# Token stage: the products of cosine and sine with the decay move from VectorE to GpSimd

### Which function is being tuned?

```python
dt = jnp.exp(log_dt)                     # (256,)
w = -jnp.exp(log_w_real) + 1j * w_imag   # (256, 64)
dtA = w * dt[:, None]
K = dtA[:, :, None] * jnp.arange(512)    # (256, 64, 512)
Cm = Cc * (jnp.exp(dtA) - 1.0) / w       # (16, 256, 64)
h = 2 * jnp.einsum('chn,hnl->chl', Cm, jnp.exp(K)).real
...
h = h + attn(layernorm(h))
h = h + ffn(layernorm(h))
```

### What was edited?

GpSimd gets the two products, sine first, behind the same data; VectorE's two, and their two waits, go. GpSimd also waits until TensorE has read the slot that it writes (`sums_ready`), for which VectorE waited at the head of `middle`, as it still does. Tiles, semaphores and their counts stay as they are, and so does everything outside the token stage.

```diff
@@ gpsimd
             pool.wait_ge(positions, 3)
             nc.gpsimd.tensor_copy(pos[:], pos_i[:]).then_inc(positions, 1)
+            for k in range(CHUNKS):
+                slot = k % 2
+                if k >= 2:
+                    pool.wait_ge(sums_ready, k - 1)
+                pool.wait_ge(decay_ready, k + 1)
+                pool.wait_ge(trig_step, 3 * k + 1)
+                nc.gpsimd.tensor_tensor(e_nim[:, slot], nsin[:, slot], decay[:, k % DECAYS], ALU.mult).then_inc(e_ready, 1)
+                pool.wait_ge(trig_step, 3 * k + 3)
+                nc.gpsimd.tensor_tensor(e_re[:, slot], phase[:, slot], decay[:, k % DECAYS], ALU.mult).then_inc(e_ready, 1)
@@ vector, middle(k)
                 V.tensor_tensor(p_im[:, slot], p_t[:, 0], p_t[:, 1], ALU.subtract).then_inc(p_ready, 1)
-                dve.wait_ge(trig_step, 3 * k + 3)
-                dve.wait_ge(decay_ready, k + 1)
-                V.tensor_tensor(e_re[:, slot], phase[:, slot], decay[:, k % DECAYS], ALU.mult).then_inc(e_ready, 1)
-                V.tensor_tensor(e_nim[:, slot], nsin[:, slot], decay[:, k % DECAYS], ALU.mult).then_inc(e_ready, 1)
```

### Where does the old version spend its time?

One profiled execution on the slowest core, in us unless ns is written; L12 is line 12 of the kernel. 1 busy time (PEld: TensorE's weight loads), 2 busy tenths in 40 slices (PEclk: granted clock), 3 DMA queues, 4 the chain that ended last, 5 costly groups with the idle time before them and its releaser, 6 DMA issues. The chain is left out here.

```text
span 3462.3 us, 56467 instructions
## 1 busy us (share of the span) xinstructions
PE 3040.1 (88%) x17449; PEld 2673.8 (77%) x17449; DVE 2842.7 (82%) x3290; ACT 2362.6 (68%) x4689; POOL 1940.4 (56%) x1180
## 2 busy tenths in 40 slices
PE   2545557899999999999999999999999987599998
PEld 2534445698989888898989899898988877577776
DVE  8913789989899999999999999999999952177776
ACT  5615879888887978888887978788897720033332
POOL 0013577766766776776767676676768530024334
PEclk9766779899999999999999999999999999899999
DMA  1231762466666666666666666666666577611111
GB/s 39 62 94 63 257 232 79 157 213 241 223 223 238 238 229 217 244 220 235 231 228 240 225 239 222 228 219 237 238 222 249 203 262 280 230 39 56 61 50 56
DMA packets 234495, 650.48 MB, mean 188 GB/s; under 512 B 18784, under 2 KB 110176, under 8 KB 233568
## 3 DMA queue, kind: packets, MB, share of 16 engines
q1 hardware_dynamic: 234208, 646.98, 53.2%
HBM read 590.03 MB, written 56.89 MB: 187 GB/s over the span
## 5 line engine op out<-in xcount | busy, mean ns | idle before, releaser
L832 POOL TENSOR_TENSOR la_y<-la_y,la_z 128x1024 f32<-128x1024 f32 x512 | 1242.7, 2430 | 747.1 <-DVE la_z L1224 739.4
L1214 DVE TENSOR_TENSOR_SCAN la_ps_d<-la_da,la_ps_d 128x1024 f32<-128x1024 f32 x512 | 1170.0, 2285 | 72.1 <-PE la_ps_d L1423 32.3
L981 ACT ACTIVATE la_da<-la_dt,la_a 128x255 f32<-128x255 f32 x2048 | 869.9, 502 | 1.4 <-DVE la_ps_d L1214 0.8
L971 ACT ACTIVATE la_dts<-la_dtx_t,la_bc_tok 128x512 f32<-128x512 f32 x1024 | 682.9, 720 | 61.1 <-PE la_ps_d L1423 52.4
L1423 PE MATMUL la_ps_d<-la_ident,la_dts 128*128 128x128 f32 x4096 | 555.1, 280 | 120.2 <-DVE la_z L1224 92.3
L1224 DVE TENSOR_TENSOR la_z<-la_ps_d,la_c_all 128x1024 f32<-128x1024 f32 x512 | 622.7, 1216 | 18.0 <-POOL la_y L832 0.3
L1423 PEld LDWEIGHTS la_ps_d<-la_ident,la_dts 128*128 128x128 f32 x4096 | 487.4, 145 | 188.2 <-issue 105.3
L1447 PE MATMUL la_ps_p<-la_u_t,la_ring 128*128 128x256 f32 x2048 | 514.6, 402 | 36.9 <-DVE la_t L1252 30.4
L1438 PE MATMUL la_ps_q<-la_e_hi,la_x_hi 128*128 128x384 f32 x2048 | 486.6, 359 | 41.6 <-DMA la_e_lo<-wlo_scratch 31.6
L1447 PEld LDWEIGHTS la_ps_p<-la_u_t,la_ring 128*128 128x128 f32 x2048 | 404.3, 204 | 92.8 <-issue 40.3
L1240 DVE SCALAR_TENSOR_TENSOR la_qkv<-la_ps_q,la_wl,la_qkv 128x384 f32<-128x384 f32 x480 | 289.3, 603 | 194.1 <-PE la_ps_q L1438 192.8
(11 more groups left out here) (258 smaller groups left out, 3501.0 us busy)
## 6 DMA issues: line engine op xcount, KB each, us to landing
la_e_hi<-whi_scratch SPq DMA_DIRECT2D x256, 768.0 KB, 4.3
la_e_lo<-wlo_scratch SPq DMA_DIRECT2D x256, 768.0 KB, 5.9
la_ring<-in_w_in SPq DMA_DIRECT2D x128, 512.0 KB, 4.2
la_c_all<-c_scratch SPq DMA_DIRECT2D x128, 256.0 KB, 4.8
la_ring<-in_w_out SPq DMA_DIRECT2D x64, 512.0 KB, 5.7
la_qkv<-in_w_qkv SPq DMA_DIRECT2D x32, 384.0 KB, 4.4
whi_scratch<-la_e_hi SPq DMA_DIRECT2D x32, 384.0 KB, 2.3
wlo_scratch<-la_e_lo SPq DMA_DIRECT2D x32, 384.0 KB, 3.3
```

The source lines that it names most:

```text
L832: G.tensor_tensor(y[:, ch], y[:, ch], z[:, s % 2], ALU.add).then_inc(y_added, 1)
L971: A.activation(dts[:, t % 2, j], dtx_t[:, j, half * HP:(half + 1) * HP], ACT.Copy, scale=bc_tok[:, slot, j, n:n + 1]).then_inc(dts_ready, 1)
L981: A.activation(da[:, t % DA_SLOTS, i, 1:T], dt[:, slot, c, 1:T], ACT.Exp, scale=a_w[:, c, n:n + 1])\
L1214: V.tensor_tensor_scan(ps_d[:, s % 2], da[:, s % DA_SLOTS].rearrange("p i t -> p (i t)"), ps_d[:, s % 2], 0.0, ALU.mult, ALU.add).then_inc ...
```

### How long did it take before?

| | us |
|---|---|
| median of three executions | 3465.69 |
| the profiled execution | 3464.02 |
| its span in the profile | 3462.3 |
| busy over the whole span: PE / DVE / ACT / POOL | 3040.1 / 2842.7 / 2362.6 / 1940.4 |
| token stage: first product of a chunk on VectorE starts | 46.24 |
| last of VectorE's products starts | 172.21 |
| last copy out of PSUM starts | 181.84 |
| first instruction of the layer stage starts | 189.46 |

### What happened to the run time?

Change in run time: +1.2%.

The changed kernel takes 3502.38 us (median of four, 3497.83 to 3504.43) against 3463.67 us of the kernel before (3460.61 to 3471.36): a ratio of 1.0117, interval 1.0099 to 1.0135. It is slower by 38.7 us, 1.2%; 3501 us had been predicted. The profiled execution took 3501.89 us, its span is 3500.1 us.

What follows compares the result with a forecast made beforehand. VectorE was taken to bound the token stage. A chunk at 12.9 + 9.2 = 22.1 us against 17.5, less 0.5, gives +4.1 us, times eight +33; with +2 at the tail, 3465.7 + 35 = 3501 us, range 3487 to 3514.

Steps and rivals of the forecast that it cites:

- VectorE bounds the token stage, and the next stage waits for its end: Token stage: VectorE works without a gap, 17.50 us per chunk; anything won or lost there reaches the end in full.
- GpSimd needs about 4.6 us for a 128x2048 product: Token stage, moved products: from 4.67 us for two 128x1024 float32 products, about 4.6 us each, 9.2 us the pair.
- The two engines exclude each other: Token stage loop: VectorE and GpSimd instructions on SBUF operands exclude each other, except for some 0.15 us at each handover.
- A chunk costs 22.1 us, less 0.5 for handovers, +4.1 us over 17.5: Token stage, each chunk: VectorE's remaining 12.9 us plus GpSimd's 9.2 us add up; over eight chunks +33 us.
- +2 us at the tail, since the last TensorE chunk may meet a lower clock after a longer pause: End of the token stage: TensorE's last chunk may run at a lower clock after a longer pause, estimated +2 us.

### Why was the prediction right, and the step that missed?

The forecast was 3501 us, slower, with a range of 3487 to 3514 us; measured were 3502.38 us against 3463.67 us. The main cause is that VectorE's and GpSimd's instructions exclude each other, but for some 0.2 us, when VectorE reads two SBUF operands, or one at double rate, while GpSimd works on its product of SBUF operands. The 16 products that left VectorE took it 2.29 us each and now hold it up for 4.29 us each from GpSimd: 2.0 us more each, 32.1 us together. The forecast added 35 us to a kernel before of 3465.7 us, whose median is 3463.67 us over four executions; the stage gave 34.05 us, and that the total agrees within 1.4 us is in part luck.

- **VectorE bounds the token stage, and the next stage waits for its end.** It held. The next stage, the layer stage, starts 34.05 us later (189.46, then 223.51 us), VectorE's last instruction ends 32.1 us later. The remaining 3.8 us of the profiled spans lie in unchanged code, where runs of kernels with the same later stages scatter by 7.6 us.
- **GpSimd needs about 4.6 us for a 128x2048 product.** It held: 4.49 to 4.57 us where it isn't held up.
- **The two engines exclude each other.** It held, and was shown three ways. VectorE's 1.22 us product took 5.56 us under a GpSimd product and ended 1.08 us after it. With both products left on VectorE and 16 more on GpSimd that nobody waits for, the kernel took 3511.45 us against 3460.22, so it is no matter of waiting for results. With the products on GpSimd and VectorE's second operands in PSUM, the kernel took 3436.21 us against 3460.22, and a chunk 14.15 us in place of 21.5; with the same operands and the products on VectorE the layer stage started at 197.40 us in place of 170.07, so it is the exclusion that the PSUM operands remove. (Both kernels with PSUM operands leave out parts of the sums to make room.) VectorE still wrote into SBUF there without being held up, so it is its second SBUF input, or the double rate, that counts; whether GpSimd's reads or its writes are what it meets was not told apart.
- **A chunk costs 22.1 us, less 0.5 for handovers, +4.1 us over 17.5.** It held. Measured are 21.47 us (91.84 to 113.31), +3.97 us. Over the stage: 32.1 us of delay plus 36.6 us of products removed is 68.7 us, or 4.29 us for each of 16 products of 4.5 us; some 0.2 us of each overlaps with its neighbour.
- **+2 us at the tail, since the last TensorE chunk may meet a lower clock after a longer pause.** This step missed: the size, 1.9 us, was right by luck, since no working stood behind it, and the clock makes less than half of it. The last chunk itself ran at a granted clock of 1.00 of full speed (2.4 GHz) and took TensorE 7.0 us (208.91 to 215.90), against 7.3 us before (174.59 to 181.84). It starts late because the chunk ahead of it isn't done: 2.27 us after VectorE's last instruction, where before it was 0.09 us. Two things make that. VectorE's work on the last chunk took 11.7 us before and takes 7.3 us now, without the products; TensorE needed 8.8 us for the chunk ahead, which fitted under 11.7 and doesn't under 7.3: 1.5 us, which the shorter work alone makes. And that chunk now takes 9.6 us: after a pause of 11.43 us TensorE ran at half the full clock (1.2 GHz) for 4.7 us, where before, after 8.47 us, it did so for 3.2 us. That is the other 0.8 us: the lower clock of the forecast, in the chunk before the one that was named. The last chunk's own 0.3 us less leaves 1.9 us of the sum. Why the stretch at 1.2 GHz is longer stays open, as the pause alone doesn't explain it: before, two earlier chunks had slightly shorter pauses (8.05 and 8.26 us) and longer such stretches (about 4.1 and 3.6 us).
- **What the forecast left out.** The chain of short 128x128 instructions that VectorE works through ahead of its first chunk. GpSimd's first four products fell on this chain, and four of its instructions took 4.5 to 4.6 us in place of 0.29. That looks like half of the loss, and is none of its own: with GpSimd held back until this chain was over, the layer stage started at 222.89 us in place of 223.51.

The Trainium skill, page "SBUF — State Buffer", section "Who interferes with whom", says that VectorE and GpSimd share one pair of SBUF ports as an exclusive lock, held for a whole instruction, which matters when VectorE runs a mode that uses both of its port pairs, or has two SBUF inputs while GpSimd reads SBUF. The traces agree: 5.56 us in place of 1.22 for a product of two SBUF operands, 5.41 in place of 1.23 for the double-rate rounding, and no lengthening, 1.22 and 2.29 us, with at most one SBUF input at the single rate. The page "VectorE: DVE Perf Modes" of the Trainium skill, section "Why PSUM operands drop a tier", says that a PSUM operand takes float32 back to the single rate. The trace agrees: the rounding takes 1.23 us into SBUF and 2.29 us into PSUM.

### What carries over to other kernels?

Before work is moved from VectorE to GpSimd, look for a place in the trace where the two already overlap, and compare the length of an instruction there with its length alone. If they exclude each other, the move pays only where GpSimd's length is below what it takes off VectorE (here 4.3 us were paid for 2.29), or, by the same reckoning though not tried here, where VectorE would have waited anyway. It is not enough that GpSimd is idle and that its total fits under VectorE's: VectorE's second operand in PSUM decided whether the same move cost 33 us or gained 27. PSUM has to have the room, though. In this kernel the sums use the whole tile that the stage holds there (8 x 512 float32 per partition), and the kernels that showed the 27 us left parts of them out; against the kernel before, with its faster rounding, the stage was 19.4 us shorter. Whether right sums and these operands fit into PSUM together was not tried.

### What was not expected of the hardware?

- A GpSimd product of 128x2048 float32 whose two inputs and output are one tile took 3.60 us, with three different tiles 4.5 us. Why was not tried.
- The engines take turns. After a GpSimd product VectorE got one instruction, and GpSimd's next one, already started, waited for it: GpSimd's mean for the second product of a chunk is 5.25 us for 4.5 us of work. With GpSimd started late, a VectorE product of 2.29 us held up in this way showed 6.59 us.
